# A selective scan with attention and experts on eight cores: exps and gates normalised on ScalarE, small vectors in one transfer

**Trace summary.** The page is one execution under the profiler, slowest core; times in us unless marked ns, Lnnn a source line. Parts: engine busy times, 40 slices in busy tenths (PEclk is TensorE's granted clock), DMA queues, the critical chain, the costliest instruction groups (busy, mean ns, idle before and its releaser), DMA issues.

```text
span 4370.0 us, 82137 instructions; the slowest of 8 cores (4338.8 to 4370.1 us)
## 1 busy us (share of the span) xinstructions
PE 3459.5 (79%) x23764; PEld 1862.1 (43%) x24192; DVE 3629.1 (83%) x3462; ACT 2668.6 (61%) x5096; POOL 3173.2 (73%) x2005
## 2 busy tenths in 40 slices
PE   0899896657777878887888788878887888787878
PEld 0344443334434444444444444444444444454433
DVE  0567755969889999999999899989998999899971
ACT  0677875656556666666666566666665666576640
POOL 1355555868867888788878887888788877887760
PEclk9999997778889999999999999999998999899999
DMA  8787875566754646454645464646454645464547
GB/s 109 249 277 272 280 251 145 116 135 155 177 188 150 189 159 190 149 180 157 192 150 172 158 190 152 186 157 192 145 181 151 188 147 182 160 192 150 179 146 252
DMA packets 370769, 780.70 MB, mean 179 GB/s; under 512 B 109263, under 2 KB 262479, under 8 KB 328464
## 3 DMA queue, kind: packets, MB, share of 16 engines
q1 hardware_dynamic: 349168, 698.83, 49.6%
q0 software_dynamic: 18608, 68.20, 7.6%
q10 hardware_dynamic: 2560, 8.39, 0.8%
HBM read 691.63 MB, written 143.72 MB: 191 GB/s over the span
## 4 chain that ended last, share of the span: by engine, by line
PE 47%; DVE 17%; issue 15%; DMA 6%; ACT 6%; SPq 4%; POOL 3%; ACTq 1%; DVEq 1%; POOLq 0%
PE pb L966 17%; DVE h_q L1154 13%; PE pb L744 7%; PE pb L753 5%; PE pb L677 4%; PE pb L682 3%; SPq L429 3%; DMA f_wa<-wq_b 2%; ACT dA L1412 2%; POOL prod L1519 1%; DMA win<-win_b 1%; PE F L783 1%; PE G L783 1%; PE F L841 1%; POOL diagB L1473 1%
## 5 line engine op out<-in xcount | busy, mean ns | idle before, releaser
L1519 POOL TENSOR_TENSOR prod<-h_q,Cbc 128x2048 bf16<-128x2048 bf16 x512 | 2095.7, 4093 | 590.4 <-PE pb L753 472.7
L1412 ACT ACTIVATE dA<-dt_fm,A_sb 128x512 f32<-128x512 f32 x2048 | 1428.9, 719 | 931.2 <-DVE h_q L1154 916.1
L1154 DVE TENSOR_TENSOR_SCAN h_q<-dA,hstate,pb 128x512 bf16<-128x512 f32 x1536 | 1868.9, 1261 | 146.0 <-PE pb L744 106.1
L966 PE MATMUL pb<-f_we,f_h2e 128*128 128x512 bf16 x4834 | 1338.7, 402 | 40.2 <-DMA f_h2e<-yt_scr 17.3
L744 PE MATMUL pb<-diagB,uT 128*128 128x128 bf16 x8192 | 809.4, 228 | 511.3 <-DVE h_q L1154 503.1
L744 PEld LDWEIGHTS pb<-diagB,uT 128*128 128x128 bf16 x8192 | 580.6, 102 | 920.8 <-issue 771.8
L1154 DVE TENSOR_TENSOR_SCAN h_q<-dA,pb 128x512 bf16<-128x512 f32 x512 | 590.3, 1200 | 116.7 <-PE pb L744 83.3
L966 PEld LDWEIGHTS pb<-f_we,f_h2e 128*128 128x128 bf16 x5120 | 470.7, 102 | 397.3 <-issue 94.5
L753 PE MATMUL pb<-prod,s_eyebf 128*128 128x512 bf16 x1955 | 536.4, 394 | 19.8 <-POOL prod L1519 14.3
L1041 DVE SCALAR_TENSOR_TENSOR ct<-xs,convw_sb,ct 128x512 f32<-128x512 f32 x384 | 316.4, 825 | 175.0 <-ACT ct L1232 97.6
L1135 DVE TENSOR_TENSOR f_h2e<-f_h2fm,f_gbc 128x2048 bf16<-128x2048 bf16 x128 | 309.5, 2418 | 10.5 <-DMA f_gbc<-g_scr 5.6
(11 more groups left out here) (147 smaller groups left out, 3898.7 us busy)
## 6 DMA issues: line engine op xcount, KB each, us to landing
f_we<-we_b SPq DMA_DIRECT2D x320, 1024.0 KB, 6.0
win<-win_b SPq DMA_DIRECT2D x128, 512.0 KB, 6.1
f_wa<-wq_b SPq DMA_DIRECT2D x32, 1024.0 KB, 9.2
f_wa<-wo_b SPq DMA_DIRECT2D x32, 1024.0 KB, 8.1
xn_scr<-xn_tm SPq DMA_DIRECT2D x32, 512.0 KB, 6.9
z_scr<-z_out POOLq DMA_DIRECT2D x128, 128.0 KB, 5.4
xc_scr<-xc_all POOLq DMA_DIRECT2D x128, 128.0 KB, 5.7
s_scr<-sx_tm SPq DMA_DIRECT2D x32, 512.0 KB, 8.9
```

The costliest lines, as they stand in the source:

```text
L966: mm = e.matmul(pb[4 + j][:], h2e[use % 4][:, k, j * 128:(j + 1) * 128], webuf[q % NW][:, k, :], start=(first and k == 0), stop=(last and ...
L1154: e.tensor_tensor_scan(h_q[v % 3][:, n % 4, :], dA[g % ND][:], pb[g % 3][:], 0.0 if c % 4 == 0 else hstate[:, i, n:n + 1], ALU.mult, ALU.a ...
L1412: e.activation(dA[g % ND][:], dt_fm[o % 2][:], AF.Exp, bias=0.0, scale=A_sb[:, i * DS + n:i * DS + n + 1]).then_inc(s_da, 1)
L1519: e.tensor_tensor(prod[v % 2][:], h_q[v % 3][:], Cbc[:, 4 * q:4 * q + 4, :], ALU.mult).then_inc(s_prod, 1)
```

**Old kernel.**

- time, median of 3 runs: 4364.62 us (4362.94 to 4528.17)
- profiled execution, its own time: 4371.61 us
- its span on the slowest core: 4370.0 us
- TensorE busy: 3459.5 us (79%)
- VectorE busy: 3629.1 us (83%)
- ScalarE busy: 2668.6 us (61%)
- GpSimd busy: 3173.2 us (73%)
- chain that ended last: TensorE 47%, VectorE 17%, issue 15%, DMA 6%, ScalarE 6%

**Task.**

```python
def mamba(x, ...):          # DM 1024, DI 2048, DS 16
    xn = layernorm(x) * ln_g + ln_b
    xs, z = split(xn @ W_in.T)
    xc = silu(causal_conv4(xs) + conv_b)
    dt_lo, B, C = split(xc @ W_xp.T)
    dt = softplus(dt_lo @ W_dt.T + b_dt);  A = -exp(A_log)
    h[t] = exp(dt[t] A) * h[t-1] + dt[t] xc[t] B[t]      # per channel, 16 states
    y[t] = sum_n h[t, n] C[t, n]
    return x + ((y + xc * D) * silu(z)) @ W_out.T

def ffn(x, ...):            # 16 heads of 64, attention over the heads of one token
    h = rmsnorm(x) * gamma1
    q = h @ Wq + bq;  k, v = split((h @ Wdown + bdown) @ Wup + bup)
    x = x + softmax(q k^T / 8) v @ Wo + bo
    h2 = rmsnorm(x) * gamma2
    gate = softmax(h2 @ Wg + bg)                         # 8 experts
    return x + sum_e gate_e * (h2 @ We[e])
```

**Modification.**

- The exps of attention, and the gates, are multiplied by the reciprocal of their sum on ScalarE (one copy with a scale for each of 8 groups of 128 columns, at t = 13; two for the gates) and no longer by one instruction on VectorE. The reciprocals stay there.
- Eleven small vectors come as one input of 128 rows, in one transfer; TensorE, VectorE and ScalarE begin after it and the bf16 identity, GpSimd's rounding of W_in waits for the same, and the other seven constants are awaited only ahead of stage two.
- The second half of Wq is rounded in stage one, in four pieces, as the first.
- y + D xc stands one state further on, at n = 9.
- At the beginning of stage two x and z of the first block are loaded ahead of C, and the rows for attention behind it.

```diff
+VECTORS = (("A", ID * DS), ("D", ID), ("convw", ID * DC), ("convb", ID), ("bdt", ID), ("lng", KD), ("lnb", KD),
+           ("g1", KD), ("g2", KD), ("bq", KD), ("bupk", KD))
...
+    vec_h = din("vec", [128, sum(w for _, w in VECTORS)])
...
@@ stage_one_done
+            e.wait_ge(s_const, 16 * N_CONST)
...
@@ sync
+            e.dma_start(out=vec_sb[:], in_=vec_h).then_inc(s_vec, 16)
+            e.dma_start(out=eyebf[:], in_=eyebf_h).then_inc(s_vec, 16)
             cl(eye32[:], eye32_h)
-            cl(eyebf[:], eyebf_h)
-            cl(A_sb[:], alog_h.rearrange("(i p) n -> p i n", p=128))
-            cl(D_sb[:], dvec_h.rearrange("(i p) -> p i", p=128))
-            cl(convw_sb[:], convw_h.rearrange("(i p) c -> p i c", p=128))
...
-            cl(bupk_sb[:], bupk_h.rearrange("(k p) -> p k", p=128))
...
                     if b == 0:
-                        e.wait_ge(s_wca[1], 16)
+                        e.wait_ge(s_wca[1], 64)
                     load_wa(wq_scr, 1)
...
             load_dt_rows(0)
-            load_norm_rows(0)
+            load_xz(0)
             for q in range(4):
                 load_c_rows(0, q)
-            for o in range(2):
-                load_xz(o)
+            load_norm_rows(0)
+            load_xz(1)
...
@@ tensor (the same in vector and scalar)
-            e.wait_ge(s_const, 16 * N_CONST)
+            e.wait_ge(s_vec, 32)
...
@@ vector
                     if t == 8:
                         e.wait_ge(s_ex, 8 * b + 2 * j + 2)
-                        vv.up(e.reciprocal(prc[:], psm[:]))
-                    if t == 9:
                         if 4 * b + j >= 1:
-                            e.wait_ge(s_ptr, 4 * b + j)
-                        vv.own()
-                        e.tensor_tensor(pn[:], pex[:], prc[:].unsqueeze(2).broadcast_to([128, 8, 128]), ALU.mult).then_inc(s_nm, 1)
+                            e.wait_ge(s_nm, 4 * b + j)
+                        e.reciprocal(prc[:], psm[:]).then_inc(s_rc, 1)
...
-                    vv.up(e.reciprocal(grc[:], gsm[:]))
-                    vv.own()
-                    e.tensor_tensor(gn[:], gex[:], grc[:].unsqueeze(2).broadcast_to([128, 2, E]), ALU.mult).then_inc(s_gn, 1)
+                    e.reciprocal(grc[:], gsm[:]).then_inc(s_grc, 1)
...
-                if n == 8 and 1 <= o <= NO:
+                if n == 9 and 1 <= o <= NO:
                     finish_block(o - 1)
...
@@ scalar
+            def normalised(b, j):
+                e.wait_ge(s_rc, 4 * b + j + 1)
+                if 4 * b + j >= 1:
+                    e.wait_ge(s_ptr, 4 * b + j)
+                for g in range(8):
+                    no = e.activation(pn[:, g, :], pex[:, g, :], AF.Copy, bias=0.0, scale=prc[:, g:g + 1])
+                no.then_inc(s_nm, 1)
...
+                    if t == 13:
+                        normalised(b, P - 2)
...
+                if P == 8 and t == 8:
+                    e.wait_ge(s_grc, b + 1)
+                    if b >= 1:
+                        e.wait_ge(s_gt, b)
+                    for j in range(2):
+                        gs = e.activation(gn[:, j, :], gex[:, j, :], AF.Copy, bias=0.0, scale=grc[:, j:j + 1])
+                    gs.then_inc(s_gn, 1)
...
@@ gpsimd
             for j in range(4):
                 e.wait_ge(s_x0[j], 16)
+            e.wait_ge(s_vec, 32)
             for i in range(ID):
                 e.dma_start(out=win_scr[i], in_=win_h[i]).then_inc(s_wc[i // 2], 16)
...
-                if i == 8 and 2 <= c < 6:
-                    k = 2 * (c - 2)
-                    e.dma_start(out=by_half(wq_scr, 0)[:, k:k + 2, :], in_=by_half(wq_h, 0)[:, k:k + 2, :]).then_inc(s_wca[0], 16)
+                if i in (8, 14) and 2 <= c < 6:
+                    k, half = 2 * (c - 2), i // 14
+                    e.dma_start(out=by_half(wq_scr, half)[:, k:k + 2, :], in_=by_half(wq_h, half)[:, k:k + 2, :]).then_inc(s_wca[half], 16)
...
-            e.dma_start(out=by_half(wq_scr, 1), in_=by_half(wq_h, 1)).then_inc(s_wca[1], 16)
```

More of the change, by code:

```diff
@@ L63, in build_nc @@
     we_h = din("we", [E, 2, 128, KD * 512])
[L64 to L73, removed]
+    vec_h = din("vec", [128, sum(w for _, w in VECTORS)])
     bdown_h = din("bdown", [LR])
-    bupk_h = din("bupk", [DM])
     bo_h = din("bo", [DM])
@@ L105, in build_nc @@
         consts_sb = sb("consts_sb", [128, 4])
[L106 to L109, removed]
+        vec_sb = sb("vec_sb", [128, sum(w for _, w in VECTORS)])
+        col, of_vec = 0, {}
+        for name, w in VECTORS:
+            of_vec[name] = vec_sb[:, col:col + w]
+            col += w
+        A_sb, D_sb, convw_sb, convb_sb, bdt_sb = (of_vec[n] for n in ("A", "D", "convw", "convb", "bdt"))
+        lng_c, lnb_c, g1c_sb, g2c_sb, bq_sb, bupk_sb = (of_vec[n] for n in ("lng", "lnb", "g1", "g2", "bq", "bupk"))
         bdown_sb = sb("bdown_sb", [64, 1])
@@ L132, in build_nc @@
         msb0 = lambda n, sh, dt=F32: mres.enter_context(nc.sbuf_tensor(n, sh, dt))
[L133 to L139, removed]
         Btok = msb0("Btok", [128, MC, 4, DS], BF16)
@@ L221, in build_nc @@
         mres.close()
+        s_vec = sem("s_vec")
         s_const = sem("s_const")
@@ L288, in build_nc @@
         top.enter_context(ctx)
-        N_CONST = 19
+        N_CONST = 7
         by_half = lambda ap, half: ap.rearrange("p (k m) -> p k m", k=KD)[:, :, half * 512:(half + 1) * 512]
@@ L325, in build_nc @@
         s_ex = sem("s_ex")
+        s_nm = sem("s_nm")
         s_pT = sem("s_pT")
@@ L331, in build_nc @@
         s_gx = sem("s_gx")
+        s_gn = sem("s_gn")
         s_tr1 = sem("s_tr1")
@@ L346, in build_nc @@
         s_mx = sem("s_mx")
-        s_nm = sem("s_nm")
+        s_rc = sem("s_rc")
         s_x1 = sem("s_x1")
         s_lg = sem("s_lg")
-        s_gn = sem("s_gn")
+        s_grc = sem("s_grc")
         s_gb = sem("s_gb")
@@ L1057, in _ @@
                 normed_rows(0, j)
-            e.wait_ge(s_const, 16 * N_CONST)
-            e.tensor_scalar(bq_sb[:], bq_sb[:], 0.125, None, ALU.mult, ALU.bypass).then_inc(s_small, 1)
+            e.wait_ge(s_vec, 32)
+            e.tensor_scalar(bq_sb, bq_sb, 0.125, None, ALU.mult, ALU.bypass).then_inc(s_small, 1)
             e.wait_ge(s_aexp, 1)
-            e.tensor_scalar(A_sb[:], A_sb[:], -1.0, None, ALU.mult, ALU.bypass).then_inc(s_small, 1)
+            e.tensor_scalar(A_sb, A_sb, -1.0, None, ALU.mult, ALU.bypass).then_inc(s_small, 1)
             for o in range(NO):
@@ L1117, in attention @@
                     if b >= 1:
-                        e.wait_ge(s_gt, b)
-                    vv.up(e.reciprocal(grc[:], gsm[:]))
-                    vv.own()
-                    e.tensor_tensor(gn[:], gex[:], grc[:].unsqueeze(2).broadcast_to([128, 2, E]), ALU.mult).then_inc(s_gn, 1)
+                        e.wait_ge(s_gn, b)
+                    e.reciprocal(grc[:], gsm[:]).then_inc(s_grc, 1)
                 if (P, t) == (8, 5):
@@ L1219, in _ @@
                 rows_for_w_in(0, j)
-            e.wait_ge(s_const, 16 * N_CONST)
-            e.activation(A_sb[:], A_sb[:], AF.Exp, bias=0.0, scale=1.0).then_inc(s_aexp, 1)
+            e.wait_ge(s_vec, 32)
+            e.activation(A_sb, A_sb, AF.Exp, bias=0.0, scale=1.0).then_inc(s_aexp, 1)
             transposed_out(0)
@@ L1568, in host_common @@
     bup = f32(L0_ffn_bup)
+    cols = lambda a: f32(a).reshape(-1, 128, f32(a).size // f32(a).shape[0]).transpose(1, 0, 2).reshape(128, -1)
+    vectors = {"A": cols(L0_attn_A_log), "D": cols(L0_attn_D), "convw": cols(L0_attn_conv_w), "convb": cols(L0_attn_conv_b),
+               "bdt": cols(L0_attn_b_dt), "lng": cols(L0_attn_ln_g), "lnb": cols(L0_attn_ln_b), "g1": cols(L0_ffn_gamma1),
+               "g2": cols(L0_ffn_gamma2), "bq": cols(L0_ffn_bq), "bupk": cols(bup[perm_k])}
     common = {
@@ L1580, in host_common @@
         "we": f32(np.asarray(L0_ffn_We).reshape(E, KD, 128, 2, 512).transpose(0, 3, 2, 1, 4).reshape(E, 2, 128, KD * 512)),
[L1581 to L1590, removed]
+        "vec": np.ascontiguousarray(np.concatenate([vectors[n] for n, _ in VECTORS], axis=1)),
         "bdown": f32(L0_ffn_bdown),
-        "bupk": np.ascontiguousarray(bup[perm_k]),
         "bo": f32(L0_ffn_bo),
```

**Estimate beforehand.** The prediction took VectorE to set the pace most of the time, with TensorE sharing the chain. From 4364.6 us it subtracted 100, 25, 40 and 20 us to reach about 4180 us, 8 in 10 between 4100 and 4265.

**Outcome.** Run time went down by 5.5%.

The changed kernel takes 4124.89 us, median of 4 runs (4119.35 to 4130.09), against 4363.78 us: a ratio of 0.9445, 95% interval 0.9427 to 0.9463, or 239 us less. The prediction was 4180 us, 4100 to 4265.

The account below looks back on a forecast made before the run.

Parts of the forecast that it names:

- The direction and the path: Whole kernel: faster by over 2%, chance 0.87, mainly by taking work from VectorE, which sets the pace most of the time.
- the discount: Main stage: TensorE shares the chain, so two thirds of the exps' 155 us on VectorE come back, 100 us.
- y + D xc one state further on: Main stage: the 56 us of waits for TensorE mostly vanish, and half may be real, 25 us.
- The start: Before stage two: one transfer removes small packets, TensorE begins 80 us earlier, W_in's rounding must feed it; 40 us counted.
- The beginning of stage two: Second half of Wq rounded in stage one, x and z loaded before C: 20 us off a 24.8 us wait.
- The rival: ScalarE's copies stop TensorE 2 us per round, W_in's rounding eats the start's gain: about 4310 us, within 2%, chance 0.10.
- the work and the waits of VectorE: Main stage: 100 us from the exps' scaling leaving VectorE and 25 us from the waits of y + D xc.

**Why the prediction was right, and which terms were off.**

**Main cause: the time came from VectorE, which sets the pace of stage two.** With the exps and the gates scaled on VectorE and y + D xc at its old place again, and all else of the change kept, the kernel took 0.9958 of the time before, where the whole change took 0.9445. So 5.1 of the 5.6% are these three; the loop of scans took 3504 us in that kernel, 3516 before and 3273 after (medians of the cores, as below). Inside it VectorE was busy 3212.5 us before and is busy 2992.4 now, and the rest of the loop changed only from 304.6 to 281.6 us. Put back one at a time, the exps made 127 us of loop, the gates 27, and y + D xc 36; together they make 231, because with all three back the scaling of the exps and the experts' rows multiplied by their gates also took longer on VectorE. The test from the other side: with two scans more in each of the 64 rounds of scores, read by nobody, VectorE was busy 207 us longer and the loop grew by 195 us.

**The direction and the path were right, the discount was not.** The prediction named VectorE as the engine that sets the pace and then counted only two thirds of what it loses, 100 of 155 us, because TensorE follows two or three scans behind and stands in the chain. The chain does show TensorE with 47%, but the loop followed VectorE: on every core of eight kernels with more or less work on VectorE it took VectorE's busy time plus 265 to 321 us. With the exps alone put back VectorE was busy 133 us longer in the loop and the loop grew by 127; the multiplication itself took 140 us there, against 155.5 before. The kernel's time rose by only 109 us (ratio 0.9695), which looks like the 100 that was said, but that is the time of the slowest core. In the changed kernel the slowest core lay 20 to 33 us above the median of its cores, with the exps put back 10 to 14, and the medians are 124 us apart. Why one core lags more in the changed kernel is not shown.

**The term that was missing: the gates.** Scaling 16 numbers in each partition was not counted. It took 2810 ns each time, 42.2 us in the loop. Put back alone it made the loop 27 us longer and the time about 9, which is not clear of the noise. It is not the arithmetic: the shortest of them took 175 ns, the longest 7672. These multiplications read two operands from SBUF, and so do GpSimd's products; the two engines hold each other up. Six of the 16 took 3.98 or 3.99 us: each began 0.1 us into a product on GpSimd and ended with it, as here in the kernel before:

```profile
2297.44 4.05 POOL L1519 TENSOR_TENSOR prod<-h_q,Cbc 128x2048 bf16<-128x2048 bf16 x1 [0.99 <-DVE h_q L1154]
...
2297.54 3.98 DVE L1121 TENSOR_TENSOR f_gn<-f_gex,f_grc 128x16 f32<-128x16 f32 x1
```

The two that took 0.17 and 0.18 us began while GpSimd ran nothing. The exps show both directions. In the timeline of the kernel before, one round:

```profile
2446.57 2.34 POOL L1491 TENSOR_TENSOR f_xb<-f_xb,bo_bc 128x1024 f32<-128x1024 f32 x1
2447.67 2.32 DVE L1101 TENSOR_TENSOR f_pn<-f_pex,f_prc 128x1024 bf16<-128x1024 f32 x1
2448.87 2.13 POOL L1481 TENSOR_TENSOR u_bf<-dt_fm,xc_in 128x512 bf16<-128x512 f32 x1
```

The scaling of the exps starts inside GpSimd's addition and ends 1.1 us behind the addition's end, about what its shortest instance took in all (1191 ns); GpSimd's u, 1158 ns when the scaling is on ScalarE, then takes 2.13 us and ends 1.0 us behind the scaling. On average u fell from 1566 to 1158 ns by the change. The scans, with one input in PSUM, took 1156 to 1287 ns in all kernels. The Trainium skill, "SBUF — State Buffer", section "Who interferes with whom", states that a VectorE instruction with two SBUF inputs contends with a GpSimd instruction that reads SBUF, and calls the port pair that the two share an exclusive lock. The trace agrees: 175 to 7672 ns for the gates, six of them ending with a product of GpSimd.

**y + D xc one state further on: 25 us forecast.** Half of the 56 us that VectorE waited there for TensorE was counted. The wait fell from 60.0 to 0.9 us; with the old place alone put back it was 60.0 us again on the slowest core, the rest of the loop 28 us longer, the whole loop 36 and the time 14 to 21. The half was about right.

**The start: 40 us forecast.** TensorE's wait of 123 us for the last small vector (its row names mk, the last constant awaited) was read as the price of the small packets, of which the rounding of W_in at 280 GB/s would take back some 45 us. It hid a longer one: the rounding of W_in. Waits of TensorE up to 700 us, after:

```profile
PE pb L660 <- DMA win<-win_b: 86.2, 19, 48.2
...
PE Fb L631 <- ACT xa_tm L1171: 33.5, 7, 23.1
```

TensorE transposes at 23 us, multiplies its first block of W_in at 56 us, and then stands for 48.2 us, because the next block is loaded only at 110 us. The rounding moved 9.4 MB to 9.5 MB in the first 110 us with the small packets and without them, at three quarters of the DMA engines' time; all queues together moved 108 and 144 GB/s in that stretch. With the eleven vectors as scattered transfers again the first scan began only 15 us later, and the ratio was 0.9457 against 0.9445. The step that failed took the 280 GB/s of the loads behind the start for a rate that rounding could reach. No run changed the rounding itself, so that it is the bound is read from these waits and amounts.

**The beginning of stage two: 20 us forecast.** The row was misread: the wait of 24.8 us for the second half of Wq was that of the second block of tokens, from 930 to 1010 us, while the expert weights were being rounded and loaded, and not that of the first, which Wq's rounding in stage one concerns. In the kernel before the first block, at 739 to 762 us, had no such wait. After the change the wait of the second block is still there:

```profile
PE F L766 <- DMA f_wa<-wq_b: 16.0, 1, 16.0
```

(waits from 890 to 980 us). The first scan is 25 us earlier in all, 15 of them by the vectors (the kernel with scattered vectors shows it); the remaining 10 belong to the order of the loads and to the rest of the beginning, which no run separated.

**The rival did not come.** The 2.9 us of copies between the exps and TensorE's transposes were feared to stop TensorE 2 us in each of 64 rounds. Waits from 600 to 4000 us, after:

```profile
PE Fb L808 <- ACT f_pn L1294: 21.1, 34, 1.5
```

34 waits, 21.1 us in all, none over 1.5 us, and the rest of the loop beside VectorE's busy time did not rise.

So two errors went opposite ways: the work and the waits of VectorE were forecast at 125 us and gave some 220 (0.9958 against 0.9445 of 4364 us), and the start and the beginning of stage two at 60 us and gave some 20 (the 0.4% that stayed with VectorE's part undone). The sum, 4180 us, lay 55 us off, and that it came so near is in part luck.

**What to carry to other kernels.**

Where one engine is busy over 90% of a stage, add up what leaves that engine, small instructions and waits included, at their measured durations, and count it in full until a row shows another engine at its limit; shares of the chain of waits are not a discount. An instruction whose mean is many times its shortest instance is waiting for something inside. Moving it is worth up to its mean (of 43 us for the gates 27 were seen in the loop), and such durations shift with what else runs: the exps' scaling took 140 us alone and 153 to 155 beside the other two. A wait on the last of many transfers may cover another one of the same length: look at what the DMA engines carried meanwhile, and at which block of work a longest wait belongs to.

**What the runs showed of the hardware.**

A VectorE instruction can last through several GpSimd instructions in a row. In the kernel after the sign of A is changed earlier than before, while GpSimd issues DMAs and then makes four additions, in this timeline:

```profile
23.41 11.39 DVE L1044 TENSOR_SCALAR vec_sb<-vec_sb 128x256 f32<-128x256 f32 x1 [2.24 <-ACT vec_sb L1199]
...
23.74 0.55 POOL L1426 DMA_DIRECT2D wupk_sb<-wupk  x1
...
24.82 0.57 POOL L1428 DMA_DIRECT2D wg_sb<-wg  x1
...
25.40 9.24 POOL L1435 TENSOR_TENSOR sx_tm<-x_tm,xn_tm 128x1024 f32<-128x1024 f32 x4
```

The same instruction took 0.29 us before, when GpSimd was idle; here it ended at 34.80 us, just behind the fourth addition at 34.64 us. It had begun 2 us before the first addition, while GpSimd issued DMAs, so the additions alone do not account for it. That GpSimd held it up is read from these times; no run moved it. The longest scaling of the gates, 7.67 us, lasted likewise through the rest of one product, a multiplication and a second product on GpSimd. The long instruction cost nothing here, since TensorE waited for W_in.
